# Copies of the K and Q stacks cut by head and by tile, some of them issued by ScalarE

## The diff under test

Each copy of a K tile (128 partitions into 32 partitions x 4 heads) becomes four copies, one for a head (32 partitions into 32 partitions). The permutation of K's columns goes. Batch 1's low parts are issued by ScalarE, after the exponentials of heads 4f + 4 (two of them), 4f + 5 and 4f + 6, with semaphores of their own. The q stack is copied tile by tile (12 DMAs for 6), and keeps its permutation. The waits follow.

```diff
--- before.py
+++ after.py
@@ -35,7 +35,8 @@
 HALF = 362
 KEYS = (slice(0, 362), slice(362, S))
 STACK = 3 * HD
-K_DMAS = 16 * 3
+K_DMAS = (16 * 3 * HPF, 16 * 2 * HPF)
+K_LOW_AT = {0: (0, 1), 1: (2,), 2: (3,)}
 ROWS = STACK + 2 * HPF
 NEVER = -30000.0
 
@@ -404,7 +405,8 @@
     ctx0_landed, ctx1_landed = [sem(f"ctx0_{t}") for t in range(CT)], sem("ctx1")
     wv_landed = [sem(f"wv_landed{half}") for half in range(2)]
     k_landed = [[sem(f"k_landed{b}_{f}") for f in range(FC)] for b in range(B)]
-    q_landed = [sem(f"q_landed{g}") for g in range(2)]
+    k_low_landed = [sem(f"k_low_landed{f}") for f in range(FC)]
+    q_landed = [sem(f"q_landed{f}") for f in range(FC)]
     out_stored = sem("out_stored")
     names = ("silu_done w_hi w_lo w_lo_pool zeroed mod_mm mod_copied mod_turned mod_added gated_x pool_set mask_done rows_set cleared "
              "st_x mv_x rstd_x_done x_normed st_c mv_c rstd_c_done ctx_normed x_turned xm_ready0 xm_ready1 "
@@ -475,11 +477,15 @@
             else:
                 if n == "cproj":
                     sp.wait_ge(sm["k_mm"], 4 * FC)
-                    sp.wait_ge(k_landed[1][0], K_DMAS)
-                    sp.wait_ge(k_landed[1][1], K_DMAS)
+                    sp.wait_ge(k_landed[1][0], K_DMAS[1])
+                    sp.wait_ge(k_landed[1][1], K_DMAS[1])
+                    for f in range(2):
+                        sp.wait_ge(k_low_landed[f], 16 * HPF)
                 elif n == "mod4":
-                    sp.wait_ge(k_landed[1][2], K_DMAS)
-                    sp.wait_ge(k_landed[1][3], K_DMAS)
+                    sp.wait_ge(k_landed[1][2], K_DMAS[1])
+                    sp.wait_ge(k_landed[1][3], K_DMAS[1])
+                    for f in range(2, FC):
+                        sp.wait_ge(k_low_landed[f], 16 * HPF)
                 elif n == "mod5":
                     sp.wait_ge(sm["v_mm"], 2 * CT)
                     sp.wait_ge(sm["k_mm"], 4 * FC)
@@ -488,16 +494,17 @@
 
         def stack_k(bt, f):
 
-
             if bt == 0:
                 sp.wait_ge(sm["mod_mm"], 4)
             else:
                 sp.wait_ge(sm["ts_mm"], 2 * HPF * (f + 1))
             hi, lo = k_parts(bt, f)
-            for i, part, done in ((0, hi, "k_hi_done"), (2, hi, "k_hi_done"), (1, lo, "k_lo_done")):
+            pieces = [(0, hi, "k_hi_done"), (2, hi, "k_hi_done")] + ([(1, lo, "k_lo_done")] if bt == 0 else [])
+            for i, part, done in pieces:
                 sp.wait_ge(sm[done], NTH[("K", bt, f, 1)])
-                sp.dma_start(k_stack[i * HD:(i + 1) * HD, HPF * f:HPF * f + HPF, :].bitcast(F32), part.bitcast(F32)
-                             ).then_inc(k_landed[bt][f], 16)
+                for r in range(HPF):
+                    sp.dma_start(k_stack[i * HD:(i + 1) * HD, HPF * f + r, :].bitcast(F32),
+                                 part[r * HD:(r + 1) * HD, :].bitcast(F32)).then_inc(k_landed[bt][f], 16)
 
         for step in PLAN:
             if step[0] == "load":
@@ -512,11 +519,12 @@
                     sp.dma_start(k_stack[STACK:ROWS, HPF * f:HPF * f + HPF, :].bitcast(F32),
                                  k_stack[STACK:ROWS, 0:HPF, :].bitcast(F32)).then_inc(rows_landed, 16)
             elif step[0] == "qstack":
-                for g, (first, last) in enumerate(((0, 1), (1, FC))):
+
+                for f in range(FC):
                     for i, part, done in ((0, q_hi, "q_high"), (1, q_hi, "q_high"), (2, q_lo, "q_split")):
-                        sp.wait_ge(sm[done], last)
-                        sp.dma_start(q_stack[i * HD:(i + 1) * HD, :, first:last, :].rearrange("d r f t -> d r (f t)").bitcast(F32),
-                                     part[:, first:last, :].rearrange("p f t -> p (f t)").bitcast(F32)).then_inc(q_landed[g], 16)
+                        sp.wait_ge(sm[done], f + 1)
+                        sp.dma_start(q_stack[i * HD:(i + 1) * HD, :, f, :].bitcast(F32), part[:, f, :].bitcast(F32)
+                                     ).then_inc(q_landed[f], 16)
             elif step[0] == "final":
                 for f in range(FC):
                     sp.wait_ge(sm["y_ready"], f + 1)
@@ -725,14 +733,16 @@
             elif kind == "M":
                 h, = arg
                 bt, head = divmod(h, NH)
-                if h in (0, HPF):
-                    pe.wait_ge(q_landed[h // HPF], 3 * 16)
+                if bt == 0 and head % HPF == 0:
+                    pe.wait_ge(q_landed[head // HPF], 3 * 16)
                 if h == 0:
                     pe.wait_ge(sm["q_split"], FC)
                 if h >= 2:
                     pe.wait_ge(sm["neg_done"], h - 1)
                 if head % HPF == 0:
-                    pe.wait_ge(k_landed[bt][head // HPF], K_DMAS)
+                    pe.wait_ge(k_landed[bt][head // HPF], K_DMAS[bt])
+                    if bt == 1:
+                        pe.wait_ge(k_low_landed[head // HPF], 16 * HPF)
                 for half in range(2):
                     mm = pe.matmul(bank[0:N, M_BANKS[h % 2] + half, 0:HALF], q_stack[0:STACK, head % HPF, head // HPF, cols(bt)],
                                    k_stack[0:STACK, head, HALF_AT[half]:HALF_AT[half] + HALF], start=True, stop=True)
@@ -904,9 +914,9 @@
                 bt, f, half = arg
                 act.wait_ge(sm["k_mm"], NTH[step])
                 if half == 0 and bt == 0 and f >= 2:
-                    act.wait_ge(k_landed[0][f - 2], K_DMAS)
+                    act.wait_ge(k_landed[0][f - 2], K_DMAS[0])
                 if half == 0 and bt == 1 and f < 2:
-                    act.wait_ge(k_landed[0][f + 2], K_DMAS)
+                    act.wait_ge(k_landed[0][f + 2], K_DMAS[0])
                 ks = KEYS[half]
                 act.activation(k_parts(bt, f)[0][:, ks], bank[:, at, 0:ks.stop - ks.start], ACT.Identity,
                                bias=b("kc", f)).then_inc(sm["k_hi_done"], 1)
@@ -979,6 +989,12 @@
                     act.wait_ge(sm["ts_mm"], 2 * h + half + 1)
                     act.activation(probs[h % (2 * HPF)][:, 3 * half:3 * half + 3, :].rearrange("p t q -> p (t q)"),
                                    bank[:, TS_BANK + half, 0:3 * N], ACT.Exp, scale=SCALE).then_inc(sm["ctx_exp"], 1)
+                f, at_head = divmod(h - HPF, HPF)
+                if 0 <= f < FC:
+                    for r in K_LOW_AT.get(at_head, ()):
+                        act.wait_ge(sm["k_lo_done"], NTH[("K", 1, f, 1)])
+                        act.dma_start(k_stack[HD:2 * HD, HPF * f + r, :].bitcast(F32), k_parts(1, f)[1][r * HD:(r + 1) * HD, :].bitcast(F32)
+                                      ).then_inc(k_low_landed[f], 16)
             elif kind == "ca":
                 u, = arg
                 bt, f = divmod(u, FC)
@@ -1356,8 +1372,7 @@
         return a.reshape(a.shape[:-1] + (-1, HPF, HD)).swapaxes(-1, -2).reshape(a.shape)
 
     x, cond, context = _np.asarray(x), _np.asarray(cond_1024), _np.asarray(ctx_1024)
-    w_kvc, b_kvc = _np.asarray(L0_xcond_W_kvc), _np.asarray(L0_xcond_b_kvc)
-    biases = [L0_xcond_b_mod, L0_xcond_b_qkv, L0_xcond_b_proj, by_dimension(L0_xcond_b_qc), by_dimension(b_kvc[:D]), b_kvc[D:],
+    biases = [L0_xcond_b_mod, L0_xcond_b_qkv, L0_xcond_b_proj, by_dimension(L0_xcond_b_qc), L0_xcond_b_kvc,
               L0_xcond_b_cproj, L0_xcond_b_mlp1, L0_xcond_b_mlp2]
 
     w1 = chunked(L0_xcond_W_mlp1).reshape(P, FC, MC, P).transpose(2, 0, 1, 3).reshape(MC, P, 1, D)
@@ -1367,7 +1382,7 @@
         "ident": _np.eye(P, dtype=_np.float32),
         "w_chunks": _np.ascontiguousarray(_np.stack(
             columns(L0_xcond_W_mod) + columns(L0_xcond_W_qkv) + columns(L0_xcond_W_proj) + columns(by_dimension(L0_xcond_W_qc))
-            + columns(by_dimension(w_kvc[:, :D])) + columns(w_kvc[:, D:]) + columns(L0_xcond_W_cproj))),
+            + columns(L0_xcond_W_kvc) + columns(L0_xcond_W_cproj))),
         "w_mlp": _np.ascontiguousarray(_np.concatenate([w1, w2], axis=2)),
     }
     in_maps = []
```

## The computation

```python
q_c = _ln(x) @ W_qc + b_qc                       # x: 2 x 100 x 512 on a core
kv_c = _ln(context) @ W_kvc + b_kvc              # context: 2 x 722 x 512 on a core
k_c, v_c = jnp.split(kv_c, 2, axis=-1)
c_attn_w = jax.nn.softmax(jnp.einsum('bhqd,bhsd->bhqs', q_c, k_c) * scale, axis=-1)
c_attn_out = jnp.einsum('bhqs,bhsd->bhqd', c_attn_w, v_c)
c_attn_out = c_attn_out.transpose(0, 2, 1, 3).reshape(B, N, H) @ W_cproj + b_cproj
```

## Baseline

| | |
|---|---|
| median of 3 runs | 272.53 us (271.38 to 274.53) |
| the profiled execution | 273.42 us; span of its slowest core 271.6 us, of the 8 cores 264.4 to 271.6 us |
| busy of the span | PE 235.5 us (87%), PEld 210.0, DVE 157.4, ACT 108.4, POOL 61.7 |
| queue of SyncE and ScalarE (q1) | 11302 packets, 37.64 MB, 61.7% of 16 engines' time |
| chain that ended last | PE 64%, DMA 15%, DVE 12%, ACT 3%, issue 3% |
| median time to landing of a copy of 361 KB | K high 9.1 us, K low 12.1 us; of the late tiles 10.6 and 13.0 us |
| median time to landing of the Q copies | 300 KB: high 5.7 us, low 8.2 us; 100 KB: high 2.7 us, low 2.6 us |

### Its profile

One profiled execution on the slowest core, in us unless ns is written; L12 is line 12 of the kernel. 1 busy time (PEld: TensorE's weight loads), 2 busy tenths in 40 slices (PEclk: granted clock), 3 DMA queues, 4 the chain that ended last, 5 costly groups with the idle time before them and its releaser, 6 DMA issues.

```text
span 271.6 us, 5433 instructions; the slowest of 8 cores (264.4 to 271.6 us)
## 1 busy us (share of the span) xinstructions
PE 235.5 (87%) x2144; PEld 210.0 (77%) x2144; DVE 157.4 (58%) x375; ACT 108.4 (40%) x238; POOL 61.7 (23%) x63
## 2 busy tenths in 40 slices
PE   0298999999998799999899799866979979899992
PEld 0267777488998698899789699744968968899992
DVE  2885440295655427622978647552447566978745
ACT  2313232263442223222265435535325238387730
POOL 0030000083000000000033433334234205574700
PEclk9999999999999889999999889996899999999999
DMA  6999999500699998018508979992990199000001
GB/s 175 251 299 379 315 304 353 201 0 2 95 123 131 111 130 105 8 45 115 98 2 120 122 94 139 299 163 42 293 315 11 41 294 358 10 0 2 0 0 60
DMA packets 11758, 38.08 MB, mean 140 GB/s; under 512 B 1590, under 2 KB 2614, under 8 KB 10046
## 3 DMA queue, kind: packets, MB, share of 16 engines
q1 hardware_dynamic: 11302, 37.64, 61.7%
q10 hardware_dynamic: 432, 0.11, 0.2%
HBM read 26.95 MB, written 0.41 MB: 101 GB/s over the span
## 4 chain that ended last, share of the span: by engine, by line
PE 64%; DMA 15%; DVE 12%; ACT 3%; issue 3%; SPq 1%; DVEq 0%; ACTq 0%
PE bank L286 10%; DMA k_stack<-k_lo 7%; DMA k_stack<-k_lo_late 6%; PE bank L762 5%; PE bank L862 4%; PE bank L293 4%; PE bank L581 3%; PE bank L779 3%; PE bank L583 3%; PE bank L582 3%; PE bank L595 3%; PE bank L737 3%; PE bank L555 2%; PE bank L695 2%; PE bank L596 2%
## 5 line engine op out<-in xcount | busy, mean ns | idle before, releaser
L1324 POOL TENSOR_TENSOR sums<-probs 128x300 f32<-128x300 f32 x32 | 26.6, 831 | 122.4 <-ACT probs L980 122.4
L1203 DVE TENSOR_REDUCE neg_top<-bank 100x1 f32<-100x724 f32 x32 | 28.7, 909 | 17.8 <-PE bank L737 17.6
L980 ACT ACTIVATE probs<-bank 128x300 f32<-128x300 f32 x64 | 23.6, 418 | 26.0 <-PE bank L762 24.1
L762 PEld LDWEIGHTS bank<-q_stack,k_stack 104*128 104x128 f32 x192 | 25.2, 192 | 4.1 <-issue 3.9
L762 PE MATMUL bank<-q_stack,k_stack 104*128 104x100 f32 x192 | 25.1, 269 | 3.2 <-ACT probs L980 3.2
L595 PE MATMUL bank<-c_hi,wk_hi 128*128 128x362 f32 (+1 forms) x64 | 23.0, 359 | 1.4 <-DVE k_lo L1120 1.3
L1305 POOL TENSOR_TENSOR mlp_lo<-mlp_raw,mlp_hi 128x512 fp32r<-128x512 f32 x16 | 21.6, 1371 | 10.4 <-ACT mlp_hi L884 10.4
L596 PE MATMUL bank<-c_lo,wk_hi 128*128 128x362 f32 (+1 forms) x64 | 21.0, 329 | 0.0
L597 PE MATMUL bank<-c_hi,wk_lo 128*128 128x362 f32 (+1 forms) x64 | 20.9, 327 | 0.0
L737 PE MATMUL bank<-k_stack,q_stack 96*100 96x362 f32 x64 | 16.6, 341 | 4.5 <-DMA k_stack<-k_lo_late 2.8
L884 ACT ACTIVATE mlp_hi<-mlp_raw 128x512 fp32r<-128x512 f32 x32 | 18.4, 618 | 5.0 <-DMA mlp_raw<-in_w_mlp_dram 5.0
(11 more groups left out here) (162 smaller groups left out, 520.6 us busy)
## 6 DMA issues: line engine op xcount, KB each, us to landing
mlp_raw<-in_w_mlp_dram SPq DMA_DIRECT2D x16, 512.0 KB, 10.9
mod_raw<-in_w_chunks_dram SPq DMA_DIRECT2D x6, 1024.0 KB, 15.0
k_stack<-k_hi SPq DMA_DIRECT2D x12, 361.0 KB, 9.1
c_raw<-in_ctx_dram SPq DMA_DIRECT2D x10, 256.0 KB, 5.7
k_stack<-k_lo SPq DMA_DIRECT2D x6, 361.0 KB, 12.1
k_stack<-k_hi_late SPq DMA_DIRECT2D x4, 361.0 KB, 10.6
wv_raw<-in_w_chunks_dram SPq DMA_DIRECT2D x2, 512.0 KB, 7.8
wq_raw<-in_w_chunks_dram SPq DMA_DIRECT2D x1, 1024.0 KB, 18.0
```

The source lines that it names most:

```text
L762: mm = pe.matmul(bank[0:n, TS_BANK + t // 3, (t % 3) * N:(t % 3 + 1) * N], k_stack[:, head, at_t:at_t + n], q_stack[:, head % HPF, head // ...
L1203: dve.tensor_reduce(neg_top[:, h:h + 1], bank[0:N, M_BANKS[h % 2]:M_BANKS[h % 2] + 2, 0:HALF], AX.XY, ALU.max, negate=True).then_inc(sm["n ...
L1324: pool.tensor_tensor(sums[:, h % SUM_BUFFERS], p[:, 0:3, :], p[:, 3:6, :], ALU.add).then_inc(sm["sum_done"], 1)
```

## On the chip

The edit saved 3.8% of the run time.

The changed kernel takes 261.98 us (median of 4 runs, 261.77 to 262.14) against 271.95 us, a ratio of 0.962 (95% interval 0.955 to 0.969). Measured a second time it took 261.95 us, beside 275.00 us for the kernel before, a ratio of 0.955 (0.948 to 0.963). It is about 10 us faster, where 3 were forecast. In some executions cores of the chip ran at a lower granted clock than usual and the time was some per cent longer; the medians here leave these executions out.

A forecast was written before the change was run, and what follows sets the result against it. The prediction took TensorE to bound the kernel, halted by copies where the change acts. About 4 us of waits and idle time come back, less 1 us for issue: 272.5 - 3 = 269.5 us, range 264 to 275.5.

The forecast's parts named there:

- The copies are on the path, in the self attention and in the heads: TensorE is halted by copies: in the heads 2.8 + 1.7 us of waits for low parts; self attention's DMA share 1.02.
- A copy gains a third in pace, 3 us a stack: K stack copies, cut into 32 rows to 32 partitions, gain perhaps a third in pace, about 3 us a stack.
- the 8.5 us of the estimate: Self attention: a stack of 1.08 MB was estimated to take some 8.5 us to copy, from 128 GB/s.
- the reading that a copy within SBUF runs at half the pace of a load: Copies of batch 0's stacks fill the DMA engines at 128 GB/s, while a stretch with HBM loads moves 268 GB/s.
- The copy is faster because its writes are spread: Before, four neighbouring source partitions end in one destination partition; after, 32 rows go to 32 partitions, spreading the writes better.
- ScalarE's 16 issues cost about 1 us: At 0.60 us each, 9.6 us of issuing on ScalarE; most fits its gaps, some 1 us should reach TensorE.
- The q stack's copies by tile are worth nothing: The q stack's issues start earlier by tile, which was held to be worth about nothing.
- 4 us come back and 1 us is lost: Of 7.7 us of waits in the heads and self attention's idle time about 4 us return, less 1 us: 269.5 us.

## Afterwards

### Why the forecast was too small

The main cause of the 10 us is that batch 1's K stacks, which are copied amid the heads, are cut by head and their low parts are issued by ScalarE. The copies then hold the DMA engines for about half the time, the weight loads among them land sooner, and SyncE has fewer issues to make. With batch 1's copies put back whole and all issued by SyncE, and batch 0's still cut by head, the kernel took 271.98 us, 0.990 of the time before (0.980 to 1.000), while the full change gave 0.955 to 0.962. (In that kernel batch 0's rows were read from partitions four apart, which alone left the changed kernel at 262.19 us.) The rest, 2.8 us, is the self attention, where batch 0's stacks land sooner.

- **"The copies are on the path, in the self attention and in the heads": right.** The self attention went from 31.0 to 28.2 us and the heads from 82.8 to 77.4 us; in the median core the stretch between them (33.0 us) and the one behind (57.9 and 58.0 us) did not move.
- **"A copy gains a third in pace, 3 us a stack": about right in size, but it reached TensorE another way.** A packet of 2888 bytes went from 0.39 to 0.20 us, and the 16 engines' busy time from 167.6 to 131.4 us each. From first issue to last landing a stack took 2.5 to 8.4 us less in the self attention and 2.8 and 4.1 us less for the first two of batch 1; batch 1's third took 3.7 us more and its fourth 1.2 us less. A whole copy's stack had taken 11.2 to 18.8 us by this count, not the 8.5 us of the estimate, and the reading that a copy within SBUF runs at half the pace of a load held for the whole copy alone: by packet time the cut ones run at about twice its pace. The bytes did not move much faster in the self attention (128 and 138 GB/s between 70 and 81 us): an issue of 0.58 us for 90.2 KB (92,416 bytes) allows 159 GB/s. What fell was the engines' share, from 1.02 to 0.57 there. In the heads the three weight loads among the copies were issued at the same place and landed 4 to 6 us sooner. TensorE's waits for exponentials, one of which stood behind the splitting of a weight that came late, fell from 3.2 to 0.6 us in the mean of the cores, and its waits for copies only from 5.0 to 4.3 us. The forecast counted that wait among those that partly come back, but not as the work of freed engine time.
- **"The copy is faster because its writes are spread": partly shown.** With copies of the same number and size that end in 16 partitions instead of 32, the self attention kept its 28.2 us, and the heads went from 76.8 to 81.1 us, at a DMA share of 0.88 for 137 GB/s between 143 and 150 us. So the spread matters in the heads. It is not shown that it is what made a whole copy slow: no run changed the spread of a whole copy, and a whole copy, too, ends in 32 partitions. The Trainium skill (SBUF — State Buffer, Door 1: The DMA port swizzle) has partitions 0 to 31 behind 8 of 16 ports and 0 to 15 behind 4, at about 218 and 109 GB/s. The trace agrees in direction only: 137 GB/s at a share of 0.88 would be 156 at a full one, against 124 at 0.48, or 258, with 32 partitions, both above the page's figures; and in the self attention, with one queue, 16 partitions made no difference (0.55 for 126 GB/s against 0.53 for 128).
- **"ScalarE's 16 issues cost about 1 us": wrong in sign.** With these issues given back to SyncE the kernel took 266.24 us against 261.95 us on the same chip: they bring 4.3 us. The prediction had worked out that SyncE needs 7.2 us of issuing for a stack of batch 0, but set no price on it. For batch 1 SyncE then issued without a gap from 138 to 164 us, 8.6 us for a stack, and the weight loads behind were issued 6.6 us later; the waits for exponentials came back (2.8 against 0.6 us), and the clock stayed longer at its lower level. ScalarE had room for an issue of 0.51 us. With whole copies the same move brought nothing (270.92 against 271.98 us, at ratios of 0.989 and 0.990). The Trainium skill (DMA: Bandwidth & Descriptors, Issuing engines are not separate DMA queues) says that several issuers save only the time of issue, usually small beside the transfer. The trace agrees in the kind of gain, and shows a case where it is not small: 0.58 us of issue on SyncE beside 2.2 us to landing.
- **"The q stack's copies by tile are worth nothing": right**, by the 33.0 us of that stretch before and after in the median core; no run took them alone.
- **"4 us come back and 1 us is lost": this is the step that failed.** What came back was 8.2 us, 2.8 in the self attention and 5.4 in the heads, and the 1 us lost was a gain of 4.3 us, which is part of the 8.2. The sum went by TensorE's own waits, 7.7 us in the heads, and the clock was in no term of it. In the heads the waits gave back 3.4 us in the mean of the cores (9.3 to 5.9 us without a matmul). The other 2.0 us came out of the matmuls themselves, which took 73.3 and then 71.3 us: 7.3 us of them lay at a granted clock of 0.50 before and 4.8 us after. If a matmul takes twice as long there, that is an estimated 1.3 of the 2.0 us; no run shows the clock's part by itself. In the self attention TensorE was idle for 1.3 to 2.9 us before, by core, and the three cores with 1.3 us had the clock at 0.50 for 3.4 us there; after, it was idle for 0.2 us at a clock of 1.00 in every core. The matmul time lost at the lower clock behind the waits was missed altogether.

That the loads' earlier landing and the earlier issue are what removed the waits for exponentials is read from the traces; no run moved the weight loads alone. What stays open besides: how much of the halved packet time is due to the size of a copy and how much to its spread, and what the last wait behind the 2 MB of weight loads would give.

### What to carry to other kernels

Where copies within SBUF and weight loads share the DMA engines, price a copy by the engine time it holds (share over GB/s), not only by its landing: halving it here gave 2.6 us of waits that began with late weights and 0.7 us of waits for the copies themselves, in the heads. Cutting copies into smaller ones turns a limit of the engines into one of issue, so sum the issues of each queue (0.58 us each here) against the interval in which they must be out, and give some to an engine that has gaps. Read the granted clock behind each wait as well: here the heads gained 3.4 us of waits and 2.0 us of matmul time. Test the two halves of such a change alone: cutting without the second queue brought the heads from 82.8 to 80.8 us, both together to 76.8 or 77.4 us, and the second queue without cutting left them at 85.7 us.

### What the runs showed of the hardware beyond what was expected

Reading 32 rows from partitions four apart instead of 32 neighbours, with the same destinations, cut the packet of 2888 bytes from 0.207 to 0.115 us in the self attention, where one queue issues; the share between 69 and 80 us fell from 0.53 to 0.34 at 128 GB/s both. So where the rows are read counts too. In the heads, where two queues issue, it did the opposite, 0.224 against 0.187 us, and the kernel's time was the same (262.19 and 261.95 us). Why it turns there is not shown. An issue took 0.58 us on SyncE and 0.51 us on ScalarE in the changed kernel.
